# A transformer layer on one core: batch 30's projection in other turns, unread transpositions at the beginning, and maxima rounded ahead of exponentials

## The diff under test

Three things change. The four pieces of batch 30's projection, which stood in the two steps behind the last pair (two and two), stand one by one in the steps 1, 3, 4 and 5 behind it. At the beginning TensorE gets 21 more transpositions of the identity into banks that nothing reads (6, 6, 3 and 6), with waits for the maxima of pairs 0 and 1; the raw scores of pair 3 come before the queries and keys of pair 4, and the transposition of the first four pairs' maxima before the raw scores of pair 4. And ScalarE rounds the maxima of every group of four pairs ahead of the step's exponentials, where only the last group had that order before. What is computed stays the same.

```diff
 def project_pieces(b, j):
     if b < B:
         return [(b - 2, j // 4, j // 2 % 2)] if j % 2 == 0 and b >= 2 else []
-    return {0: [(B - 2, 0, 0), (B - 2, 0, 1)], 1: [(B - 2, 1, 0), (B - 2, 1, 1)],
+    return {1: [(B - 2, 0, 0)], 3: [(B - 2, 0, 1)], 4: [(B - 2, 1, 0)], 5: [(B - 2, 1, 1)],
             LAST_OUT: [(B - 1, t, c) for t in range(NB) for c in range(H // HH)]}.get(HP * (b - B) + j, [])
...
             def first_shift_turned():
                 dst = misc_take("shift", 0)
+                kept_busy(6, dst)
                 e.wait_ge(s_mx, GP)
...
-            def kept_busy(n):
+            def kept_busy(n, bank=S):
                 for _ in range(n):
-                    e.transpose(S[:, 0:P], ident[:, :], ident[:, :])
+                    e.transpose(bank[:, 0:P], ident[:, :], ident[:, :])
...
             queries_keys(0)
+            kept_busy(6)
             max_scores(0)
             queries_keys(1)
             maxima_turned("v", "part_v")
             queries_keys(2)
             max_scores(1)
+            e.wait_ge(s_mx, 1)
+            kept_busy(6, M)
             maxima_spread("v")
             queries_keys(3)
             max_scores(2)
+            e.wait_ge(s_mx, 2)
+            kept_busy(3)
+            max_scores(3)
             queries_keys(4)
-            max_scores(3)
+            first_shift_turned()
             max_scores(4)
-            first_shift_turned()
...
             def step(t):                                   # ScalarE
                 b, j = divmod(t, HP)
-                group, last_group = shift_group(t), NP // GP - 1
-                if group == last_group:
+                group = shift_group(t)
+                if group is not None:
                     shift_rounded(group)
                 if 0 <= t < NP:
                     exps(t)
-                if group is not None and group != last_group:
-                    shift_rounded(group)
```

## The program it belongs to

```python
x = L0_attn_query                                    # 32 x 256 x 128
# attention on layernorm(x)
q = einsum('bnd,hde->bhne', n, Wq) / 8
k = einsum('bmd,hde->bhme', n, Wk)
v = einsum('bmd,hde->bhme', n, Wv)
attn = softmax(einsum('bhne,bhme->bhnm', q, k), axis=-1)
o = einsum('bhnm,bhme->bnhe', attn, v)
x = x + dot(swapaxes(o, -1, -2).reshape(B, N, E * H), Wp) + bp
# feed-forward part on layernorm(x)
h = layer_norm(n, ln1_g, ln1_b)
h = gelu(einsum('bsd,hd->bsh', h, ternary_quant(w1)) + b1)
h = layer_norm(h, ln2_g, ln2_b)
x = x + einsum('bsh,dh->bsd', h, ternary_quant(w2)) + b2
```

## Where the time went without the edit

| | |
|---|---|
| time, median of 3 (lowest to highest) | 1016.19 us (1015.86 to 1016.61) |
| the profiled execution: time, span | 1017.46 us, 1015.7 us |
| busy share of the span | PE 98%, DVE 86%, POOL 86%, PEld 77%, ACT 71% |
| chain that ended last | PE 89%, DVE 4%, ACT 2%, DMA 2%, issue 2%, POOL 1% |
| mean granted clock of TensorE | 0.997 |
| granted clock in each 5 us from 0 to 40 us | 1.00 |
| one projection piece at full clock (twelve matmuls) | 883.20 to 883.87 us |
| last exponential of attention (pair 255) | 885.08 to 886.19 us |
| first gelu (tile 0), with its table load ahead | 886.21 to 888.19 us |
| 960 to 970 us, busy of 10 us | PE 10.00, DVE 9.69, ACT 9.38, POOL 6.43 |

### Profiler output for the unedited kernel

One profiled execution on the slowest core, in us unless ns is written; L12 is line 12 of the kernel. 1 busy time (PEld: TensorE's weight loads), 2 busy tenths in 40 slices (PEclk: granted clock), 3 DMA queues, 4 the chain that ended last, 5 costly groups with the idle time before them and its releaser, 6 DMA issues.

```text
span 1015.7 us, 39195 instructions
## 1 busy us (share of the span) xinstructions
PE 991.2 (98%) x16031; PEld 783.3 (77%) x16031; DVE 871.1 (86%) x1759; ACT 716.8 (71%) x1091; POOL 874.8 (86%) x857
## 2 busy tenths in 40 slices
PE   7899999999999999999999999999999999999998
PEld 5567777878778777787777877778777777778886
DVE  6998888888788888888888888888888888778998
ACT  5667666767666666666666666666666667878995
POOL 5789989998899999999999999999999997766775
PEclk9999999999999999999999999999999999999999
DMA  6112323132322232323321332233233222543332
GB/s 142 34 29 52 51 54 60 36 50 51 73 45 47 41 71 52 51 52 72 47 52 38 50 67 51 51 51 73 52 51 51 44 40 45 73 79 72 77 84 64
DMA packets 203665, 57.82 MB, mean 57 GB/s; under 512 B 185056, under 2 KB 203232, under 8 KB 203488
## 3 DMA queue, kind: packets, MB, share of 16 engines
q1 hardware_dynamic: 201408, 54.79, 30.0%
q10 hardware_dynamic: 2080, 0.52, 0.2%
HBM read 7.21 MB, written 4.19 MB: 11 GB/s over the span
## 4 chain that ended last, share of the span: by engine, by line
PE 89%; DVE 4%; ACT 2%; DMA 2%; issue 2%; POOL 1%; POOLq 0%; DVEq 0%; ACTq 0%
PE S L603 15%; PE PV L628 8%; PE S L595 7%; PE PV L630 6%; PE PV L629 6%; PE QK L555 5%; PE M L568 5%; PE QK L557 5%; PE QK L556 5%; PE misc L662 3%; PE misc L663 3%; PE misc L664 3%; PE S L751 3%; PE misc L642 2%; PE misc L644 2%; PE misc L643 2%
## 5 line engine op out<-in xcount | busy, mean ns | idle before, releaser
L1043 POOL TENSOR_TENSOR pl<-p 128x1024 f16<-128x1024 f32 x253 | 479.4, 1895 | 68.3 <-ACT p L857 66.3
L857 ACT ACTIVATE p<-S,s_exp 128x1024 f32<-128x1024 f32 x253 | 281.8, 1114 | 119.8 <-PE S L603 119.6
L1220 DVE TENSOR_REDUCE negmax<-M 128x4 f32<-128x1024 f32 x252 | 307.4, 1220 | 48.9 <-PE M L568 46.0
L865 ACT ACTIVATE QKh<-QK 128x512 f16<-128x512 f32 x251 | 149.8, 597 | 135.2 <-PE QK L557 135.0
L628 PEld LDWEIGHTS PV<-V,p 128*128 128x128 bf16 x2048 | 185.2, 98 | 58.1 <-issue 35.0
L628 PE MATMUL PV<-V,p 128*128 128x65 f16 x2048 | 215.8, 194 | 3.9 <-DVE O L1234 2.2
L1240 DVE TENSOR_TENSOR QKl<-QK,QKh 128x512 f16<-128x512 f32 x251 | 172.8, 689 | 52.3 <-ACT QKh L865 51.6
L629 PE MATMUL PV<-V,p 128*128 128x64 f16 x2048 | 213.4, 192 | 0.0
L630 PE MATMUL PV<-V,pl 128*128 128x65 f16 x2048 | 212.5, 194 | 0.0
L629 PEld LDWEIGHTS PV<-V,p 128*128 128x128 bf16 x2048 | 189.2, 98 | 0.2
L630 PEld LDWEIGHTS PV<-V,pl 128*128 128x128 f16 x2048 | 188.8, 97 | 0.0
(11 more groups left out here) (198 smaller groups left out, 2262.9 us busy)
## 6 DMA issues: line engine op xcount, KB each, us to landing
result<-X SPq DMA_DIRECT2D x16, 256.0 KB, 2.5
X<-in_L_attn_query SPq DMA_DIRECT2D x7, 512.0 KB, 6.2
OT<-O SPq DMA_TRANSPOSE x64, 4.4
shift<-negmax SPq DMA_TRANSPOSE x63, 2.3
O<-in_L_attn_Wk ACTq DMA_DIRECT2D x2, 256.0 KB, 4.3
O<-in_L_attn_Wq SPq DMA_DIRECT2D x2, 256.0 KB, 4.6
O<-in_L_attn_Wv SPq DMA_DIRECT2D x1, 512.0 KB, 4.0
w<-in_L_ffn_w SPq DMA_DIRECT2D x2, 256.0 KB, 6.7
```

The lines of the kernel that those rows point to most:

```text
L857: e.activation(p32[r][:, :, :, :].rearrange("p i m n -> p (i m n)"), score_bank(p)[:, :], ACT.Exp, scale=s_exp[:, :]).then_inc(s_ex, 1)
L1043: e.tensor_tensor(pl[r][:, :, :, :].rearrange("p i m n -> p (i m n)"), p32[r][:, :, :, :].rearrange("p i m n -> p (i m n)"), p_high(r).rea ...
L1220: e.tensor_reduce(dst[:, :, NB * jj:NB * jj + NB], max_bank(p)[:, :].rearrange("p (i t m) -> p i t m", i=2, t=NB), AX.X, ALU.max, negate=T ...
```

## A guess before measuring

The prediction took TensorE, waiting and then running slowly where attention hands over to the feed-forward part, as what costs time. Its terms, -3.0 there, 0 at the beginning and -0.4 by the rounding, gave 1012.8 us, range 1011.2 to 1014.9.

## Timing with the edit

About level: a run takes 0.38% less time than it did.

The changed kernel takes 1013.29 us (median of 5, 1013.18 to 1013.60), against 1016.61 us (1015.86 to 1017.28) for the kernel before on the same chip. The ratio is 0.9962 with a 95% interval of 0.9951 to 0.9973: it is faster by 3.3 us. The executions also lie closer together: 0.42 us between the lowest and the highest, where before had 1.42. The records of the five executions give TensorE a mean granted clock of 0.999 to 1.000; the profiled execution of before had 0.997.

A forecast was written before the change was run, and what follows sets the result against it.

The forecast's parts named there:

- 3.0 at the handover: Attention to feed-forward: both idle stretches (2.5 us) plus half of 3.3 us at clock 0.50 (1.6), less a 1.2 us wait.
- 0.4 by the rounding: Rounding ahead of the exponentials starts the shift's transfer about 1 us sooner; TensorE's loads waited 2.0 us, mostly overlapped: -0.4 us.
- nothing at the beginning: Kernel's beginning: unread transpositions fill idle time; pair 3's maxima come 0.6 us earlier, pair 4's 0.4 us later: 0 us.
- The mechanism at the handover: After pair 253, ready work runs to 888.7, then one wait to 889.90; pair 254 starts about 889.95, 4.3 us earlier.
- the fall of the clock: At the handover the granted clock fell to 0.50 behind TensorE's waits; half of 3.3 us there, 1.6 us, was counted saved.
- The argument that ScalarE sets the pace there: At the beginning ScalarE, busy 4.92 of 5 us, sets the pace, so shifted maxima of pairs 3 and 4 change 0 us.
- The prediction's way to no gain: Before pair 254 the one wait left drops the clock; three pieces in feed-forward steps push VectorE back 2.0 us: 1015.5 us.

## Review

### Why the prediction was right in its total and wrong in two of its terms

The forecast was 1012.8 us (1011.2 to 1014.9); the kernel took 1013.29 us. It forecast 3.4 us off the 1016.19 us of the first three executions, 3.0 at the handover, 0.4 by the rounding and nothing at the beginning. Measured are 3.3 us, but put together differently: by the medians the handover brought less and the beginning more. That the total came within 0.5 us is partly luck, as the two misses cancel.

**The main cause is that batch 30's projection stands in later steps at the handover, behind work that is ready, worth 2.0 us by the medians, and beside it the unread transpositions at the beginning, worth 1.2 to 1.5 us.** With the projection alone moved the kernel took 1014.75 us against 1016.72. Without the 21 unread transpositions, and the two waits ahead of them, the changed kernel took 1014.75 us against 1013.29. Its trace puts 1.2 us of that down to the clock.

**The mechanism at the handover was right.** The forecast was that ready work (hidden tile 1, one transposition of z) stands ahead of two waits, for a residual and for transposed outputs, and that one wait of 1.2 us for pair 253's normalisation is left. The trace after shows that wait with 1.15 us. From the start of attention's last exponentials to the end of the span there are 130.6 us before and 127.3 us after, and 127.3 us again with the projection alone moved.

**Its size was probably too large, because the fall of the clock was taken for certain.** The forecast of 3.0 us counted 1.6 us for 3.3 us at half clock. The price of one fall is right: with the gaps filled by unread transpositions, and nothing moved, this stretch took 129.1 us, 1.5 less than before. But the kernel before with only the rounding changed kept both gaps (1.07 and 1.53 us), stayed at a granted clock of 1.00 and also took 129.1 us. So the gaps bring the fall in some executions only. What is saved without it is the idle time less the new wait, 129.1 - 127.3 = 1.8 us, and the medians gave 2.0 us for the projection moved alone and 1.8 for it moved in pairs. Their intervals, 1.4 to 3.7 and 1.1 to 3.1 us, still admit 3.0. The Trainium skill, "TensorE: Matmul & The Clock Gate", section "Terms", prices the slow time by one minus the share of pulses passed, here half; an estimate by that rule is about 1.6 us for 3.3 us, and the traces agree at the handover with 1.5. At the beginning, where TensorE has idle time, 3.4 us at half clock cost less, 0.65 to 1.2 us in three traces.

**The step that failed is "the unread transpositions return nothing, as the clock at the beginning is already 1.00".** It read one profiled execution for all. In the traces of four kernels that had before's beginning (the projection moved alone, moved in pairs, the rounding alone, the gaps filled) the clock fell between 18 and 28 us, and so it did in the changed kernel without the transpositions. That last one ran from 23.9 to 27.3 us at a granted clock of 0.50, had its exponentials 1.6 us later from step 2 to the last step (0.4 of it at step 0, ahead of the fall), and took 1.46 us more. With the transpositions in, the executions of the changed kernel had a mean clock of 0.999 to 1.000 and lay within 0.42 us; before's ranged over 3.3 us in one set of 27. It was not a matter of single traces: 25 of those 27 had a mean clock of 0.994 to 0.998, and so had all seven of the changed kernel without the transpositions (0.996 to 0.998), while six with the transpositions in and only the rounding put back had 0.998 to 1.000. The argument that ScalarE sets the pace there (busy 4.92 of 5 us from 20 to 25 us) holds up to about 25 us only. Right behind, it waits 0.90 us for TensorE's scores at full clock already, and at half clock it also waited 0.35 and 0.68 us for queries and keys, so a slower TensorE shows in the time. The transpositions fill idle time and delay nothing that shows, as forecast (the exponentials of step 0 start at 23.70 for before's 23.86), and what they return is the clock of the work behind them.

The Trainium skill, "TensorE: Matmul & The Clock Gate", section "What's actually happening", says that the hardware's monitor of activity runs freely and doesn't start over with a kernel, and explains by it that the moment at which the clock rises differs from execution to execution. The traces here show the like for the falls: the same code at the beginning had no fall in one profiled execution and falls that began at about 18.9, 20.8 and 23.6 us in others. That the monitor's position is the reason was not tested.

**The rounding was about right, and its place can be named.** The forecast was 0.4 us by a transfer of the shift (the rounded maxima on their way to TensorE) that starts about 1 us earlier. At step 54 of before, ScalarE takes a group of weight scalings first, then the exponentials, then the rounding; two steps later TensorE's loads wait for the transfer. Timeline of before:

```profile
211.81 1.26 ACT L908 ACTIVATE above<-tern,gs 128x128 f32<-128x128 f32 x4
212.97 1.10 ACT L857 ACTIVATE p<-S,s_exp 128x1024 f32<-128x1024 f32 x1
213.97 0.20 ACT L847 ACTIVATE negmax<-negmax 128x16 f16<-128x16 f32 x1
...
218.45 0.11 PEld L595 LDWEIGHTS S<-shift,sel 64*128 64x128 f16 x4 [0.98 <-DMA shift<-negmax]
```

The same place after:

```profile
212.69 0.20 ACT L853 ACTIVATE negmax<-negmax 128x16 f16<-128x16 f32 x1
212.79 1.10 ACT L863 ACTIVATE p<-S,s_exp 128x1024 f32<-128x1024 f32 x1
...
217.61 0.11 PEld L595 LDWEIGHTS S<-shift,sel 64*128 64x128 f16 x4 [0.42 <-issue]
```

The rounding comes 1.3 us earlier, of which 0.3 us come from further ahead, and delays nothing. Against before, the distance of the exponentials grows by 0.8 us (0.2 at step 52, 0.6 at step 56), in the trace with the rounding alone changed as well; with the rounding put back in the changed kernel it is 0.3 us, all at step 56. Put back there, the kernel took 1013.97 us, 0.7 more. With the rounding alone changed the time didn't move (1016.69 against 1016.72), under a spread of 3.7 us that comes from elsewhere.

**The fear that the pieces hold back the feed-forward steps didn't come true.** The prediction's way to no gain was that the one wait left drops the clock and the pieces push VectorE back by 2.0 us; its 1015.5 us isn't the sum of these terms, as 2.0 and 1.6 on 1012.8 give 1016.4. The wait of 1.15 us left the clock at 1.00. In pairs, one step later than before, they took 1014.94 us, and spread over four steps 1014.75 us; both have 127.3 us behind the last exponentials.

By the medians the parts taken one by one add to more than the whole (2.0 + 1.5 + 0.7 = 4.2 against 3.3). The intervals of the ratios are about 1 us wide on either side, as before's executions spread, so this is no contradiction, but the shares are known no better than that. One path through the kernels does add up: from before's 1016.72 us to 1014.75 with the projection moved, to 1014.75 again with the rounding and the new order at the beginning added, and to 1013.29 with the transpositions and their waits. On this path the rounding and the order return nothing that shows as long as the clock falls. A possible reason, not tested, is that the fall cost 1.2 us in the trace with the new order and 0.65 and 0.69 us in two traces with before's order. How often the clock falls at each place, and what the new order of scores and shift is worth by itself, was not measured.

### What to carry to other kernels

Where TensorE has gaps, one profiled execution with the clock at 1.00 doesn't say that the clock holds there: look at the mean clock of every execution and the spread of the times, and at the same stretch in every trace of neighbouring kernels, before the clock is called settled. Fill such gaps ahead of a dense stretch with work that is ready, or with unread transpositions if none is; here they delayed nothing that shows. And price a lost clock by the slow time it brings times how often it comes, separately from the idle time, which is lost every time.

### What the runs showed of the hardware

The granted clock fell to 0.50 behind idle stretches of which none was long: 1.07 and 1.43 us with 0.84 us of work between them at the handover. With 1.07 and 1.53 us at the same place it didn't fall in another execution. A fall at the handover cost 1.5 us of a span of 1015.7. At the beginning the price changed from kernel to kernel, read from the exponentials. In the changed kernel without the transpositions they are 0.38 us behind the changed kernel's at step 0 and 1.59 us behind at step 2, so that the fall made 1.2 us. With the gaps at the handover filled, and with the pieces moved in pairs, they are 0.65 and 0.69 us further behind before's at step 2 than at step 0. All three had 3.4 us at half clock.

With 21 transpositions of the identity into banks that nothing reads, between the first products of the kernel, the mean clock of five executions was 0.999 to 1.000, and without them and their two waits 0.996 to 0.998 in seven. A kernel's spread can be the sign of a clock that comes and goes. Executions of before lay within 3.3 us (1015.31 to 1018.63) in one set, and those of the changed kernel within 0.42 us.
